# Counting products of dense edges: one-column openings, no closing products, twelve register values a load

**Profiler page.** How to read it: one execution, slowest core, us unless ns; L and a number is a source line. 1 busy time by engine, 2 the same in 40 slices (tenths; PEclk the granted TensorE clock), 3 DMA queues, 4 the chain that set the end, 5 groups by cost and what they waited for, 6 DMA issues and landing times.

```text
span 5909.3 us, 79991 instructions
## 1 busy us (share of the span) xinstructions
PE 4778.1 (81%) x20415; PEld 3437.1 (58%) x20415; DVE 3681.9 (62%) x9969; ACT 1421.3 (24%) x3629; POOL 3262.4 (55%) x3256
## 2 busy tenths in 40 slices
PE   5878876777888886888887888887888887777776
PEld 4544432345666664666665666665666665566565
DVE  7998885565666664555554555555555555566665
ACT  1046653212545552111111111111111111011011
POOL 0058871002666664666665666665666665666664
PEclk8999998999999998999998999998899998888888
DMA  1000016312555556555555555555555555444444
GB/s 49 1 1 1 1 20 227 142 63 87 159 155 159 159 159 173 157 159 158 153 161 155 160 159 155 158 158 162 154 157 158 158 157 150 148 142 145 145 141 125
DMA packets 398885, 772.61 MB, mean 131 GB/s; under 512 B 77327, under 2 KB 166113, under 8 KB 398424
## 3 DMA queue, kind: packets, MB, share of 16 engines
q0 software_dynamic: 150720, 386.19, 24.3%
q1 hardware_dynamic: 246824, 380.53, 19.1%
q10 hardware_dynamic: 1008, 1.84, 0.1%
HBM read 652.04 MB, written 115.89 MB: 130 GB/s over the span
## 4 chain that ended last, share of the span: by engine, by line
PE 65%; issue 14%; DVE 10%; another core or an unknown queue 5%; ACT 2%; DVEq 1%; DMA 1%; POOL 1%; SPq 0%; ACTq 0%
PE psum L738 25%; PE psum L761 21%; PE psum L692 6%; PE psum L810 3%; PE psum L843 2%; PE psum L796 2%; DVE arena L1433 2%; DVE arena L1306 2%; DVE arena L1293 2%; PE psum L702 2%; PE psum L705 1%; DVE arena L1241 1%; PE psum L624 1%; PE psum L684 1%
## 5 line engine op out<-in xcount | busy, mean ns | idle before, releaser
L586 POOL DMA_INDIRECT msg<-h_table,g_rel x1880 | 1793.7, 954 | 1077.7 <-issue 432.0
L1433 DVE TENSOR_TENSOR arena<-arena,psum 128x256 f32 x2940 | 1221.2, 415 | 1475.1 <-PE psum L761 1030.5
L761 PE MATMUL psum<-msg,emat 128*128 128x256 f32 x4704 | 1451.3, 405 | 157.0 <-issue 75.2
L761 PEld LDWEIGHTS psum<-msg,emat 128*128 128x128 f32 x4704 | 947.8, 204 | 471.7 <-issue 285.4
L738 PE MATMUL psum<-arena,emat 128*128 128x256 f32 x3200 | 918.3, 406 | 223.1 <-issue 222.4
L1412 DVE TENSOR_SCALAR emat<-iota,node,weight 128x128 f32<-128x128 f32 x2352 | 863.1, 369 | 125.4 <-issue 38.6
L586 POOL DMA_INDIRECT msg<-h_table,g_src x472 | 456.5, 967 | 732.0 <-PE psum L761 594.0
L738 PEld LDWEIGHTS psum<-arena,emat 128*128 128x128 f32 x3200 | 634.7, 203 | 384.2 <-issue 296.2
L568 POOL DMA_INDIRECT placed_rows<-leaving,idx x300 | 440.0, 1467 | 424.1 <-issue 417.4
L586 POOL DMA_INDIRECT hout<-h_table,g_rel x472 | 449.8, 953 | 286.0 <-PE psum L761 107.5
L796 PE MATMUL psum<-arena,emat 125*128 125x453 f16 x2000 | 448.4, 358 | 85.9 <-DVE arena L1306 85.9
(11 more groups left out here) (253 smaller groups left out, 5397.8 us busy)
## 6 DMA issues: line engine op xcount, KB each, us to landing
emat<-count_blocks SPq DMA_DIRECT2D x496, 256.0 KB
more_blocks<-count_blocks SPq DMA_DIRECT2D x372, 256.0 KB
count_blocks<-emat SPq DMA_DIRECT2D x200, 256.0 KB
h_table<-hout SPq DMA_DIRECT2D x100, 512.0 KB
msg<-h_table,g_rel POOLq DMA_INDIRECT x1880
arena<-h_table SPq DMA_DIRECT2D x24, 512.0 KB
msg<-h_table,g_src POOLq DMA_INDIRECT x472
hout<-h_table,g_rel POOLq DMA_INDIRECT x472
```

The lines of the kernel that those rows point to most:

```text
L586: pool.indirect_dma_start(out=slots[n % RING], out_offset=None, in_=table[:, :], in_offset=bass.IndirectOffsetOnAxis(ap=rows[:, t:t + 1], ...
L761: pe.matmul(agg_ps[n % NPS], emat[:, n % BODY, :], slots[n % RING], start=True, stop=True).then_inc(s_mm, 1)
L1433: dve.tensor_tensor(a, a, agg_ps[n % NPS], ALU.add).then_inc(s_acc, 1)
```

**Old kernel.**

| | before |
|---|---|
| time, median of 3 runs | 5910.18 us (5909.73 to 5913.58) |
| profiled execution, its own time | 5911.04 us |
| its span | 5909.3 us |
| mean granted TensorE clock | 0.917 |
| busy: TensorE products | 4778.1 us (81%) |
| busy: VectorE | 3681.9 us (62%) |
| busy: ScalarE | 1421.3 us (24%) |
| busy: GpSimd | 3262.4 us (55%) |

**Computes.**

```python
cnt = cnt.at[dst, edge_type].add(1.0)
inv_deg = 1.0 / jnp.maximum(cnt[dst, edge_type], 1.0)
...
h = jnp.einsum('ni,rio->rno', X, W)
msg = h[etype, src] * inv_deg[:, None]
agg = jax.ops.segment_sum(msg, dst, num_segments=X.shape[0])
```

**Change tried.** A set is opened by a product of one column in place of 512, with start and stop both set. The closing products go, and with them the field `shut`; the counting products have stop set, and the last one of a tile signals `s_built` (before, a closing product of the next tile did). TensorE no longer waits for `s_built` itself. Three values a tile are kept in place of four, and the twelve of four tiles are read by one load in place of two loads of eight. VectorE's preparation of `shut` (three operations) is gone.

```diff
-        TURNS = (R - 1) * D // 4
+        TURNS = (R - 1) * D // 3
...
             def begin_set(at):
-                return pe.matmul(cols(psum, at, R * P), zeros16[:, 0:P], zeros16[:, :],
-                                 start=True, stop=False)
-
-            def end_set(at):
                 return pe.matmul(cols(psum, at, 1), zeros16[:, 0:P], zeros16[:, 0:1],
-                                 start=False, stop=True)
+                                 start=True, stop=True)
 
             def build_counts():
                 for c in range(KH):
-                    begin_set(NOWHERE + c * R * P)
                     begin_set(c * R * P)
                 for t in range(DT):
                     k = t % FEW
                     if k == 0:
-                        turn = []
-                        for u in range(t, min(DT, t + FEW), 2):
-                            few = slice(4 * (u % TURNS), 4 * (u % TURNS + 2))
-                            _, two = nc.values_load_multi_w_load_instructions(
-                                turns[u // TURNS][0:1, few], engines=[mybir.EngineType.PE],
-                                min_val=0, max_val=NOWHERE,
-                                skip_runtime_bounds_check_because="a count, 0, AW or NOWHERE")
-                            turn += two
-                    after, at, opened, shut = turn[4 * k:4 * k + 4]
+                        few = slice(3 * (t % TURNS), 3 * (t % TURNS + min(FEW, DT - t)))
+                        _, turn = nc.values_load_multi_w_load_instructions(
+                            turns[t // TURNS][0:1, few], engines=[mybir.EngineType.PE],
+                            min_val=0, max_val=NOWHERE,
+                            skip_runtime_bounds_check_because="a count, 0, AW or NOWHERE")
+                    after, at, opened = turn[3 * k:3 * k + 3]
                     if t:
                         pe.wait_ge(s_free, after & 127)
                         for c in range(KH):
-                            mm = end_set(shut + c * R * P if c else shut)
-                            if c == KH - 1:
-                                mm.then_inc(s_built, 1)
                             begin_set(opened + c * R * P if c else opened)
-                        pe.wait_ge(s_built, t)
                     pe.wait_ge(s_oh, t + 1)
                     for c in range(KH):
-                        pe.matmul(cols(psum, at + c * R * P if c else at, R * P),
-                                  src_hot[t % OH][:, c * P:(c + 1) * P], key_hot[t % OH],
-                                  start=False, stop=False)
-                for c in range(KH):
-                    end_set(NOWHERE + c * R * P)
-                for c in range(KH):
-                    mm = end_set((ND - 1) % 2 * AW + c * R * P)
-                mm.then_inc(s_built, 1)
+                        mm = pe.matmul(cols(psum, at + c * R * P if c else at, R * P),
+                                       src_hot[t % OH][:, c * P:(c + 1) * P], key_hot[t % OH],
+                                       start=False, stop=True, skip_group_check=True)
+                    mm.then_inc(s_built, 1)
```

More of the change, by code:

```diff
@@ L228, in build_program @@
         is_new = msg[0:1, 8:12, :].rearrange("p a b -> p (a b)")[:, 0:DT].bitcast(i32)
-        turns_i = msg[0:1, 0:8, :].rearrange("p a b -> p (a b)")[:, 0:4 * DT].bitcast(i32)
-        after_of, set_of, open_of, shut_of = (
-            turns_i.rearrange("p (t v) -> p t v", v=4)[:, :, k] for k in range(4))
+        turns_i = msg[0:1, 0:8, :].rearrange("p a b -> p (a b)")[:, 0:3 * DT].bitcast(i32)
+        after_of, set_of, open_of = (
+            turns_i.rearrange("p (t v) -> p t v", v=3)[:, :, k] for k in range(3))
         before16 = small(EP, EP // 2 + 1, f16)[:, 0:EP]
@@ L1265, in _ @@
                                           ALU.mult))
-            done(dve.tensor_scalar(shut_of, set_of, -1.0, float(AW - NOWHERE), ALU.mult, ALU.add))
-            done(dve.tensor_tensor(shut_of, shut_of, is_new, ALU.mult))
             done(dve.tensor_scalar(open_of, open_of, float(NOWHERE), None, ALU.add))
-            done(dve.tensor_scalar(shut_of, shut_of, float(NOWHERE), None, ALU.add))
-            done(dve.tensor_copy(turns[0], turns_i[:, 0:4 * TURNS]))
-            dve.tensor_copy(turns[1][:, 0:4 * (DT - TURNS)], turns_i[:, 4 * TURNS:4 * DT]
+            done(dve.tensor_copy(turns[0], turns_i[:, 0:3 * TURNS]))
+            dve.tensor_copy(turns[1][:, 0:3 * (DT - TURNS)], turns_i[:, 3 * TURNS:3 * DT]
                             ).then_inc(s_win, 1)
```

**Effect.** Run time went down by 2.6%.

The changed kernel takes 5755.36 us (5749.26 to 5763.06, 8 runs) against 5909.95 us (5905.47 to 5915.33, 8 runs) of the kernel before: ratio 0.9739, 95% interval 0.9728 to 0.9749. That is 155 us less, where 72 us were forecast; the time lies under the forecast range of 5800 to 5875 us.

The account below looks back on a forecast made before the run. TensorE sets the counting stage's pace, then VectorE and, early on, storing; 65 us late plus 20 to 25 us early give about 85 us, less some 13 us for the clock, about 1 us from preparation: 5838 us, range 5800 to 5875.

Parts of the forecast that it names:

- Removed are two wide zero products: TensorE's counting stage: two 512-column zero products a tile go, some 0.22 us apart each, with two one-column products; 0.55 us left.
- the 3.2 us forecast: TensorE, counting stage: four tiles take 4 x 0.55 us plus 1.0 us for one register load, against about 5.85 us before.
- VectorE becomes the limit at 1.1 us a tile: Late part, 1088 to 1395 us: VectorE's comparisons, weight products and register loads hold about 217 tiles, now 1.41 us; saves 65 us.
- Storing holds the first part near 2.4 us a set: 922 to 1088 us: copy, issue and store through two buffers hold each set, now 2.8 us; saves 20 to 25 us.
- Some 13 us off for the clock: Counting stage: with fewer products TensorE's clock may fall again, a tile then taking 1.2 to 1.4 us; some 13 us deducted.
- the strongest way to no gain: Counting stage: clock stays at half, remaining products double, tile stays at 1.4 us or more; time 5915 us.

**Why the forecast was wrong.**

The direction and the stage were right. The forecast was 5838 us, 72 us less than before; 155 us less were measured.

**The step that failed: the size of the limit behind TensorE.** The forecast held that VectorE would be the limit at 1.1 us a tile; it was, at 0.88 us. That is 47 us of the 83 us missed. The first part of the stage, held too slow by some 20 us, and 13 us taken off for the clock make up the rest. Each has its paragraph below.

**Main cause of the gain: TensorE had set the pace at 1.41 us a tile, and what held it was the steps of its sequencer, not the columns of its products.** The sequencer issues TensorE's products. It computes an address for each product whose place is in a register, computes one wait count a tile (how many copies must be done before a PSUM pair is used again), reads registers, and takes a step of its own for a second wait ahead of a product. The records of 100 us show one such wait step a tile in the kernel before (68 tiles) and none in the changed kernel, and one computed wait count a tile in the changed kernel (112 tiles) as in the one before:

```profile
L841 PEldq EVENT_SEMAPHORE  x68: 51/51/51, 1101.4 to 1199.6; - x68
```

```profile
L826 PEldq ALU_OP  x112: 32/32/32, 1100.7 to 1198.6; - x112
```

Steps follow each other at 0.12 us: in the trace with two more narrow products a tile, four addresses one after another start at 1205.26, 1205.38, 1205.50 and 1205.63 us. Counted at that price, beside the time of the columns (0.216 us for 512, from 0.86 us for four such products in the changed kernel with wide openings, and 0.03 us for a queued narrow product), the larger of the two sums gives the distance from tile to tile in seven kernels. The two sums are estimates from these rows; the distances are measured, between register loads and at the full clock.

| kernel | steps a tile | steps, us | columns, us | measured, us |
|---|---|---|---|---|
| before | 6 addresses, count, wait: 8 | 0.96 | 0.91 | 0.99 |
| before, openings of one column | 8 | 0.96 | 0.5 | 0.97 |
| before, TensorE's wait for its own product removed | 7 | 0.84 | 0.91 | 0.91 |
| changed | 4 addresses, count: 5 | 0.60 | 0.5 | 0.60 |
| changed, that wait put back | 6 | 0.72 | 0.5 | 0.74 |
| changed, two more narrow products at addresses of their own | 7 | 0.84 | 0.5 | 0.85 |
| changed, openings of 512 columns | 5 | 0.60 | 0.86 | 0.86 |

In the kernel before the two sums lie close, so taking away only one of them gains little: with the wait gone, the columns hold the tile at 0.91 us. The change took away both. To this comes the register load, once in four tiles: 1.87 of the 5.85 us before (2.86 - 0.99), 0.89 us in the changed kernel (1.49 - 0.60). In the whole time of the kernel, as a ratio to the kernel before (0.9739 for the change): two narrow products a tile added to the changed kernel at addresses of their own gave back 63 us (0.9846), some 40 us of it without the lower clock that came along; the same two at an address used before gave back nothing (0.9747). The wait put back alone gave back 53 us (0.9829), of which the lower clock holds a large share; taken alone from the kernel before it gained 46 us (0.9921) at an unchanged clock. The two loads of eight values for four tiles, in place of one of twelve, gave back 35 us (0.9798), with the clock somewhat lower. The parts overlap and hold the clock, so their sum need not be 155 us.

**"Removed are two wide zero products": right that they left, wrong that they were the price.** The forecast took 0.99 us a tile for time of the array and cut it by columns. With the 512-column openings put back in the changed kernel, the ratio was 0.9750, the same within the measurement. A tile then takes 0.86 us of array time, but the sequencer, which needs only 0.60 us, runs ahead, and most loads of 0.85 us disappear behind queued products. With narrow openings nothing is queued and the load stands open (1.49 us from pair to pair). The same cut in the kernel before left a tile at 0.97 us in place of 0.99 where the clock was full. That TensorE came out at 3.27 us for four tiles, near the 3.2 us forecast, was luck: 0.60 and not 0.55 us a tile, set by the sequencer's steps. The Trainium skill, page "TensorE: Matmul & The Clock Gate", section "Wait — 56ns, not 53.3ns?", says that with hardware decode off the sequencer's 62 ns for a matmul become the bound once the array's work is shorter. No run here shows that figure: two more narrow products a tile without addresses of their own left the tile at 0.60 us, and the bound seen here was 0.12 us for a computed address.

**"VectorE becomes the limit at 1.1 us a tile": right engine, wrong size; this is the largest miss.** The late part (the last 214 of the 318 tiles, from 1088 us on before) went from 1.41 to 0.88 us a tile, with VectorE busy for 49.00 of 50 us from 1188 to 1238 us. The forecast took busy times (0.55 us for the two comparisons, 0.83 us for a weight product), and VectorE's instructions overlap in them. Timeline of VectorE in the kernel after, from one start to the next:

```profile
1144.42 0.28 DVE L1372 TENSOR_SCALAR emat<-iota,d_slot 128x256 f16<-128x256 f16 x1
1144.62 0.35 DVE L1374 TENSOR_SCALAR emat<-iota,d_key 128x512 f16<-128x512 f16 x1
1144.88 0.28 DVE L1372 TENSOR_SCALAR emat<-iota,d_slot 128x256 f16<-128x256 f16 x1
...
1145.34 0.74 DVE L1360 SCALAR_TENSOR_TENSOR found<-iota,key,arena 128x512 f16<-128x512 f32 x1
...
1146.01 0.28 DVE L1372 TENSOR_SCALAR emat<-iota,d_slot 128x256 f16<-128x256 f16 x1
```

Two comparisons take 0.46 us from tile to tile (1144.42 to 1144.88), not 0.55, and a weight product 0.67 us (1145.34 to 1146.01), not 0.83. So 0.46 + 0.67 x 176/318 = 0.83 us a tile, and 0.88 was measured. (1.10 - 0.88) x 214 = 47 us of the 83 us missed. VectorE and TensorE are now close: 0.83 us a tile without VectorE's register loads, and 3.27/4 = 0.82 us without the longer ones among TensorE's loads. So an addition to TensorE's array time that stays under VectorE's pace, as the wide openings do, costs next to nothing.

**"Storing holds the first part near 2.4 us a set": too cautious.** Sets 10 to 60 took 2.88 us each before and 2.19 us after, with 241 to 244 GB/s in place of 191 to 203. Up to tile 104 the kernel gained 42 us, 4 of them ahead of the stage, not 20 to 25. Waits for stores are there (29.4 us in 26 cases), but short. What holds this part now is not shown; TensorE's loads of twelve values took longer there (median 1.57 us from 922 to 1047 us, against 0.85 us later), and two more addresses a tile put set 60 at 1060.2 in place of 1047.2 us.

**"Some 13 us off for the clock": the wrong place.** In the late part the granted clock was 1.00 (1138 to 1188 us). In the first part it did fall, to 0.55 to 0.73, but in the changed kernel with 512-column openings it was 0.98 to 1.00 from 922 to 988 us and 0.90 from 988 to 1038 us, and the sets came at the same times (set 60 at 1048.0 us against 1047.2 us), so that part was not held by the clock. The fear itself was sound: the kernel before with narrow openings alone had a granted clock of 0.50 to 0.57 in every window from 922 to 1388 us and was 0.43% slower. The forecast named a clock that stays at half as the strongest way to no gain; the changed kernel escaped it. (Its "0.86 to 0.97 with TensorE busy 70 to 77%" takes in a later window; the four windows from 922 to 1088 us, to which it points, have 0.86 to 0.95 and 69 to 75%.)

**What stays open.** How much of the loss belongs to the lower clock is only estimated for the wait put back and for the two added addresses, and not at all for the loads of eight and of six values. Why the clock fell in these kernels and not in the changed one, whose products have the same columns or fewer, is not shown. Why loads of six values took 1.47 us in the median was not tried.

**What to carry to other kernels.**

Where products take their addresses from registers, count the sequencer's steps for each unit of work (computed addresses and counts, register loads, waits that stand alone) and compare their sum with the time of the array's columns; the idle time called "issue" and a distance between products that their columns don't explain point to it. Taking columns away helps only if the array is the limit, and here, in the kernel before, it came with the lower clock and a loss of 0.43%. A register load is hidden only while the sequencer is ahead of the array. For the engine that comes next as the limit, use distances from start to start, not busy times. When an experiment changes the granted clock as well, compare the distances in stretches at the same clock before giving the whole difference to its edit.

**What was not expected of the hardware.**

- Each computed address took 0.12 us of TensorE's sequencer, though its own row shows 42 to 46 ns; two more products a tile at addresses already computed left the tile at 0.60 us.
- A register load took 0.59 us for eight values, 0.85 us for twelve and 1.47 us for six (medians from 1100 to 1200 us), and for twelve 1.57 us in the first part of the stage. The Trainium skill, page "Runtime: NRT & Kernel Launch", section "Instruction fetch mechanics", gives about 200 ns a register, even in bulk, for the loads that the runtime puts into a program. For this kernel's own loads from SBUF the traces do not agree: 71 ns a value for twelve, 74 for eight and 245 for six.
- With the openings of the kernel before narrowed and nothing else, the granted clock of the window from 1188 to 1238 us was 0.53 in place of 0.97, though TensorE was busy for 40.07 us of it in place of 38.25 us. The changed kernel, with 38.89 us busy there, had 1.00.
